# Gated cross-attention with a quantised feed-forward: one projection behind the transposes, copies ahead of the norm chains, and a new deal of the last group

## The chip, the cores and the metric

The kernel runs on one core of a Trainium2 chip. The metric is the device time in microseconds (us) of one execution. The engines are TensorE (PE), VectorE (DVE), ScalarE (ACT), GpSimd (POOL) and the queue of SyncE (SP), each of which works through its own list of instructions in order; they wait for one another only through semaphores.

## The reference

16 sequences of 128 tokens, width 256, attend to 16 contexts of 128 tokens and width 512, with 16 heads of 64 and one null key and value; a gated, quantised feed-forward of width 768 follows. All is float32.

```python
x = x + tanh(g_xattn[0]) * xattn(layernorm(x), ctx, Wq, Wkv, null_kv, Wout, ln_scale, ln_bias)
x = x + tanh(g_ffn[0]) * ffn(layernorm(x), w_gate, w_up, w_down)

def xattn(x, context, ...):      # q = x Wq / 8, k and v = context Wkv, with nk and nv ahead
    attn = softmax(q k^T)
    out = layernorm(attn v Wout) * ln_scale + ln_bias
def ffn(x, ...):                 # weights in 4 bits by blocks of 32, activations in 16 bits
    up, gate = act_qdq(x w_up^T), act_qdq(x w_gate^T)
    gate = act_qdq(gate * fixed_qdq_u16(sigmoid(gate)))
    return act_qdq(gate * up) w_down^T
```

`act_qdq` scales by the largest absolute value of the whole tensor, so the feed-forward's passes meet at global maxima.

## The kernel before, in words

The attention goes through eight groups of two sequences. Group 0 is written out, groups 1 to 5 are one loop, group 6 (`penult`) and group 7 (`final`) are written out. In a group the 8 chunks of 128 query and key columns make four pairs p = 0 to 3 (`NP` = 4). A pair has two halves h (the two heads of a chunk). For each pair:

- TensorE (L696 to L728): `scores(g, p+1)`; then the units that the plan puts beside pair p; `prob_transposes(g, p, 0 and 1)`; `values(g, p-1)`. At the group's end come `scores(g+1, 0)`, `values(g, 3)`, and the plan's tail.
- ScalarE: `exps(g, p+1, h)`, four exponentials and a small one, which wait for VectorE's maxima of that half; the copies of the units out of PSUM (`split`); `out_high(g, p-2)`, the high part of `oT`.
- VectorE: `out_low(g, p-2)`; `maxima(g, p+1, h)`; `inverse_sums(g, p+1, 0)`; the work `beside(p)`; `inverse_sums(g, p+1, 1)`; its part of the units; `prob_copy(g, p, h)`, the copies of the transposed probabilities into `pT`.
- GpSimd: multiplies the probabilities of pair p+1 by the inverse sums (`normalise`), and at p = 2 adds a bias to `xr`.

A *unit* is one bank's worth of projection for the next group. `Qn` is query and key chunk n (6 matmuls of `xnT` and 12 of `ctxT`, 256 columns each), `X` the transposes of the normalised `xa` (4), `Vbh` a value projection (12 matmuls of 512 columns), `W` the output projection (48), `Fn` transposes of the feed-forward's weights, `C` a split of the context. Units use banks 6 and 7 in turn. So a unit waits until the unit two places before it has been read:

```python
if pos >= 2:
    unit_read(g, pos - 2)
```

Which unit stands beside which pair is a table: `PLAN` (groups 0 to 5), `PLAN_PENULT` and `PLAN_FINAL`. The scores of pair p+1 use the bank into which the transposes of pair p-1 went, so they wait for VectorE's copy of that (`pt_copied`, L665 and on). Scores and maxima of one pair have one bank per half.

`beside(p)` (L1366) holds VectorE's other work: at p = 0 the inverse root and the final normalisation of the output of the group before (`attention_rstd`, `attention_norm`, result `y`); at p = 1 the LayerNorm of `x` for the group after the next (`ln_stats`, `ln_rstd`, `ln_apply`), whose result `xa` the unit X transposes; at p = 2 the statistics of `y`, at p = 3 its range; in group 0 the feed-forward's weights (`weight_scales`, `weight_integers`, `weight_values`), in group 6 `weight_values(2)`. An inverse root is 11 small instructions, each waiting for the one before.

The queue of SyncE, in `group_dma(g)`: loads `xa` and `craw`, waits for `y` and stores it in `x2_scratch`, loads `xr`. Behind the last group's it waits for the unit Q7 and the stores, and loads all 14 stored rows into `x2all`, which the feed-forward starts from.

Of the kernel before, what the change touches and what calls it, by code (L numbers as in the profile page):

```python
# [72 lines left out]
def gated_cross_attention_ffn(nc, x, ctx, g_xattn, g_ffn, Wq, Wkv, null_kv, Wout, ln_scale, ln_bias,  # L73
                              w_gate, w_up, w_down, out):
    B, S, D = x.shape
    C = ctx.shape[1] * ctx.shape[2]
# [25 lines left out]
    PLAN = ([["Q0", "Q1", "Q2"], ["Q3", "Q4", "Q5"], ["Q6", "Q7", "X"], ["V00", "V10"]], [],  # L102
            ["V01", "V11", "C", "W"])
    PLAN_PENULT = ([["Q0", "Q1"], ["Q2", "Q3"], ["Q4", "Q5"], ["V00", "V10"]], [], ["W"])
    PLAN_FINAL = ([["Q6", "Q7"], ["V01", "V11"], [], ["F0", "F1"]], ["F2", "F3", "F4"],
                  ["F5", "F6", "F7", "F8", "W"])
    BODY, PENULT, FINAL = ([u for part in slots + [mid, tail] for u in part if u != "C"]
# [62 lines left out]
    with keep:  # L170
# [163 lines left out]

        x2all_in, xaffine, xi_vector, xi_scalar = sem("x2all_in"), sem("xaffine"), sem("xi_vector"), sem("xi_scalar")
# [160 lines left out]
        def _(sp):  # L496
# [35 lines left out]
            group_dma(NG - 1)  # L532

            sp.wait_ge(unit_done, units(NG - 1)[1] + FINAL.index("Q7") + 1)
            sp.wait_ge(x2_out, 16 * (NG - 1))
            sp.dma_start(x2all[:, 0:(NG - 1) * GB, :], x2_t[:, 0:(NG - 1) * GB, :]).then_inc(x2all_in, 16)
# [31 lines left out]
        def _(pe):  # L568
# [134 lines left out]
            def group(g):  # L703
# [9 lines left out]
                for p in range(NP):  # L713
                    if p + 1 < NP:
                        scores(g, p + 1)
                    run(slots[p])
                    for h in range(2):
                        prob_transposes(g, p, h)
                    if p:
                        values(g, p - 1)  # L720
                if not (isinstance(g, int) and g == NG - 1):
                    scores(g + 1, 0)
# [98 lines left out]
        def _(act):  # L821
# [70 lines left out]
            def group(g):  # L892
# [12 lines left out]
                for p in range(NP):  # L905
                    if p >= 2:
                        out_high(g, p - 2)
                    if p + 1 < NP:
                        exps(g, p + 1, 0)
                    run(slots[p][:1])  # L910
                    if p + 1 < NP:
                        exps(g, p + 1, 1)
                    run(slots[p][1:])
                out_high(g, NP - 2)
# [27 lines left out]
            def x_normalise(t):  # L942
                last_pair = t == NT // 2 - 1
                if t == 0:
                    act.wait_ge(x2all_in, 16)
                if t == 0 or last_pair:
                    act.wait_ge(xaffine, 2 if last_pair else 1)
# [135 lines left out]
        def _(dve):  # L1083
# [266 lines left out]
            def group(g):  # L1350
# [4 lines left out]
                def run(part):  # L1355
                    nonlocal pos
                    for u in part:
# [5 lines left out]
                        if u == "F8":  # L1363
                            dve.wait_ge(x2_stats, 2 * (NG - 1) - 1)
# [5 lines left out]
                def beside(p):  # L1370
# [8 lines left out]
                    if p == 2 and not first:  # L1379
                        x2_statistics(g - 1, y[:, :, :])  # L1380
                    if p == 3 and not first and not final:
# [7 lines left out]
                    if first and p == 3:  # L1389
                        weight_values(1)  # L1390
                        weight_scales(2)
                    if penult and p == 1:
                        weight_values(2)

                for p in range(NP):
                    if p >= 2:
                        out_low(g, p - 2)
                    if p + 1 < NP:
                        for h in range(2):
                            maxima(g, p + 1, h)  # L1400
                        inverse_sums(g, p + 1, 0)
# [347 lines left out]
```

## Time and profile before

| | before |
|---|---|
| median of 3 runs (lowest, highest) | 587.47 us (586.0, 589.77) |
| profiled execution: its time, its span | 587.8 us, 585.7 us |
| busy: PE, PEld, DVE, ACT, POOL | 519.4 (89%), 460.1 (79%), 425.0 (73%), 315.3 (54%), 127.4 (22%) us |
| mean granted TensorE clock | 0.968 |
| group 0 first scores of pair 1 / group 1 / group 6 / group 7 / first transposes of the feed-forward | 48.07 / 98.93 / 342.71 / 385.76 / 430.65 us |
| PE's scores waiting for DVE's `pT` | 13.9 us, 8 times |
| PE's W in group 6 waiting for DVE's `oT` | 0.91 us |
| group 1, DVE: statistics of `y` (123.02 to 124.38), range of `y` | 1.4 us, 1.2 us |
| the load of `x2all` issued; 1792 KB, median from issue to landing | 396.74 us; 7.4 us |

How to read it: the busy times are sums over the span, for a page of the profile whose slices show PE at nine tenths or more in nearly all of the attention (the first 430 us). Idle time of an engine that is not the bound costs nothing. DVE's 73% is an average over chains of small instructions that wait for each other and long ones that do not.

### The profile page before, as it was taken

The numbers are of one execution on the slowest core, as the hardware profiler recorded it, in microseconds if no ns is written. First come the engines' busy times: TensorE is split into PE (matmuls) and PEld (weight loads), VectorE is DVE, ScalarE is ACT, GpSimd is POOL, SyncE is SP. The second block draws the span as 40 slices with busy tenths as digits, with TensorE's granted clock in tenths as the row PEclk, the third lists the DMA queues.
The fourth block names the chain that finished last, engine by engine and source line by source line (L and its number), as shares of the span: only waits on it lengthen the run. The fifth ranks groups of instructions, "written<-read, shape, count | busy, mean of one in ns | idle before, by whom it ended". The sixth has DMA issues, their size and how long they took to land. (4 is left out here: it accounts for less than half of the span.)

```text
span 585.7 us, 11010 instructions
## 1 busy us (share of the span) xinstructions
PE 519.4 (89%) x3932; PEld 460.1 (79%) x3932; DVE 425.0 (73%) x1080; ACT 315.3 (54%) x967; POOL 127.4 (22%) x129
## 2 busy tenths in 40 slices
PE   2988999999999999999999989979688999807897
PEld 1977979888898988988889888868566878704797
DVE  4678796765766576576577666665784888999896
ACT  3744523643463443364346335342668659989992
POOL 3011212221130121122113114122103108940000
PEclk9999999999999999999999998997898999957999
DMA  7922001100200110110020001005000100010033
GB/s 261 358 100 73 1 1 53 40 1 1 90 0 0 54 36 0 53 36 0 0 90 0 0 1 37 1 1 163 2 18 2 35 1 1 2 36 1 1 99 117
DMA packets 18478, 25.86 MB, mean 44 GB/s; under 512 B 1216, under 2 KB 15808, under 8 KB 18448
## 3 DMA queue, kind: packets, MB, share of 16 engines
q1 hardware_dynamic: 18192, 25.17, 12.7%
q0 software_dynamic: 256, 0.30, 0.2%
q8 instruction: 18, 0.29, 0.2%
q14 instruction: 12, 0.10, 0.1%
HBM read 21.27 MB, written 4.19 MB: 43 GB/s over the span
## 5 line engine op out<-in xcount | busy, mean ns | idle before, releaser
L855 ACT ACTIVATE probs<-bank,nmax 128x128 f32<-128x128 f32 x256 | 91.2, 383 | 113.8 <-DVE nmax L1225 113.8
L1661 POOL TENSOR_TENSOR probs<-probs,rinv 128x512 f32<-128x512 f32 x64 | 70.8, 1106 | 327.6 <-DVE rinv L1233 327.6
L622 PE MATMUL bank<-wv,ctxT 128*128 128x512 f32 x384 | 95.8, 405 | 1.5 <-DVE v L1149 1.5
L614 PE MATMUL bank<-ctxT,wk 128*128 128x256 f32 x672 | 90.1, 284 | 0.1
L622 PEld LDWEIGHTS bank<-wv,ctxT 128*128 128x128 f32 x384 | 72.4, 192 | 20.7 <-issue 2.5
L614 PEld LDWEIGHTS bank<-ctxT,wk 128*128 128x128 f32 x672 | 84.8, 191 | 0.3 <-DVE ctxT L1089 0.3
L863 ACT ACTIVATE oT<-bank,ncol 128x512 fp32r<-128x512 f32 x32 | 22.1, 690 | 70.4 <-PE bank L694 70.4
L855 ACT ACTIVATION_READ_ACCUMULATOR probs<-bank,nmax 128x1 f32 x256 | 56.9, 222 | 0.0
L614 PE MATMUL bank<-xnT,wq 128*128 128x256 f32 x336 | 51.8, 290 | 0.6 <-DVE v L1149 0.6
L670 PE MATMUL bank<-qk 64*128 64x128 f32 x512 | 38.1, 289 | 13.9 <-DVE pT L1237 13.9
L654 PE MATMUL bank<-wout,oT 128*128 128x256 f32 x384 | 47.4, 282 | 1.7 <-DVE oT L1242 0.9
L654 PEld LDWEIGHTS bank<-wout,oT 128*128 128x128 f32 x384 | 46.7, 188 | 2.9 <-DVE oT L1242 1.1
L1221 DVE TENSOR_REDUCE nmax<-bank 128x4 f32<-128x512 f32 x64 | 43.8, 684 | 6.3 <-PE bank L670 6.3
L670 PEld LDWEIGHTS bank<-qk 64*128 64x128 f32 x512 | 31.9, 191 | 19.8 <-DVE pT L1237 17.0
L614 PEld LDWEIGHTS bank<-xnT,wq 128*128 128x128 f32 x336 | 44.0, 190 | 3.4 <-DVE v L1149 0.7
L1237 DVE COPY pT<-bank 128x512 f32<-128x512 f32 x64 | 40.8, 679 | 0.0
L1242 DVE SCALAR_TENSOR_TENSOR oT<-bank,ncol,oT 128x512 fp32r<-128x512 f32 x32 | 24.0, 749 | 22.8 <-ACT oT L863 22.7
L800 PE MATMUL bank<-wd,oI 128*128 128x256 f32 x288 | 35.5, 284 | 2.7 <-DVE oI L1089 2.6
L800 PEld LDWEIGHTS bank<-wd,oI 128*128 128x128 f32 x288 | 34.8, 192 | 3.7 <-DVE oI L1089 3.7
L694 PE MATMUL bank<-pT,v 128*64 128x128 f32 x512 | 35.5, 281 | 1.4 <-DVE pT L1237 1.4
L1149 DVE TENSOR_TENSOR v<-bank,nvb 128x512 f32<-128x512 f32 x32 | 21.9, 689 | 20.1 <-PE bank L622 19.9
L781 PE MATMUL bank<-xT,wg 128*128 128x512 f32 x144 | 34.8, 404 | 1.9 <-DVE xT L1089 1.9
(170 smaller groups left out, 898.0 us busy)
## 6 DMA issues: line engine op xcount, KB each, us to landing
craw<-in_ctx SPq DMA_DIRECT2D x8, 512.0 KB, 3.5
stage<-in_L_xattn_Wkv SPq DMA_DIRECT2D x8, 512.0 KB, 11.8
xa<-in_x SPq DMA_DIRECT2D x8, 256.0 KB, 2.7
xr<-in_x SPq DMA_DIRECT2D x8, 256.0 KB, 2.7
x_scratch<-y SPq DMA_DIRECT2D x7, 256.0 KB, 2.2
x2all<-x_scratch SPq DMA_DIRECT2D x1, 1792.0 KB, 7.4
xres<-x_scratch SPq DMA_DIRECT2D x6, 256.0 KB, 2.9
out<-yout SPq DMA_DIRECT2D x6, 256.0 KB, 2.2
```

The lines of the kernel that those rows point to most:

```text
L614: last = mm(bk[:, n * TG:(n + 1) * TG], wt[a][:, k, f], act_t[b][:, k, :], start=(k == 0 and i == 0), stop=(k == kk - 1 and i == len(TERMS ...
L622: last = mm(bk[:, :], ctxT[a][:, k, b * S:(b + 1) * S], wv[w][:, k, h * 512:(h + 1) * 512], start=(k == 0 and i == 0), stop=(k == KC - 1 a ...
L654: last = mm(o, oT[a][:, k, b * S:(b + 1) * S], wout[w][:, k, :], start=(k == 0 and i == 0), stop=(k == KF - 1 and i == len(TERMS) - 1))
L670: last = mm(score_bank[p % 2][h][:, u * S:(u + 1) * S], qk[rows, c, b, :], qk[rows, c, GB + b, :], start=True, stop=True)
L694: last = mm(value_bank(p)[rows, u * S:(u + 1) * S], v[:, b, c, rows], pT[:, p % 2, h, u, :], start=True, stop=True)
L781: last = mm(bk[:, :], (wg, wu)[m][a][:, k, j * P:(j + 1) * P], xT[w][:, k, tg * 512:(tg + 1) * 512], start=(k == 0 and i == 0), stop=(k == ...
L800: last = mm(bank[tg % 2 * 4 + t][:, 0:D], oI[a][:, tg % 2, j, t * P:(t + 1) * P], wd[w][:, j, :], start=(j == 0 and i == 0), stop=(j == KI ...
L855: nc.scalar.activation(probs[:, p % 2, h, u, :], score_bank[p % 2][h][:, u * S:(u + 1) * S], ACT.Exp, bias=nmax[:, p % 2, h, u:u + 1], acc ...
L1221: V.tensor_reduce(nmax[:, p % 2, h, :], score_bank[p % 2][h][:, :].rearrange("p (u s) -> p u s", s=S), AX.X, ALU.max, negate=True).then_in ...
L1237: V.tensor_copy(pT[:, p % 2, h, :, :], transposed(p, h)[:, :].rearrange("p (u s) -> p u s", u=4)).then_inc(pt_copied, 1)
L1242: V.scalar_tensor_tensor(out=oT[1][:, 2 * p:2 * p + 2, :], in0=value_bank(p)[:, :].rearrange("p (c t) -> p c t", t=TG), scalar=ncol[:, 1:2 ...
L1661: G.tensor_tensor(probs[:, p % 2, h, :, :], probs[:, p % 2, h, :, :], rinv[:, p % 2, h, :].rearrange("p (u o) -> p u o", o=1).to_broadcast ...
```

## The change

The plan's slots become pairs: units ahead of a pair's transposes, and units behind its values. In groups 0 to 5 Q2 goes behind pair 0's transposes, in group 6 Q1, in group 7 Q7; in group 7 V01 goes behind pair 1's and V11 ahead of pair 2's. ScalarE reads `oT` of pair p-1 at the end of pair p instead of p-2 at the start. VectorE's order in a pair becomes: maxima, units ahead, copies of `pT`, both inverse sums, `out_low(p-1)`, units behind, `beside(p)`. The range of `y` moves from p = 3 to p = 2; in group 7 the statistics of `y` move behind F8. `weight_integers(2)` moves from group 0 to group 6, `weight_scales(2)` into its place, `weight_values(1)` ahead of pair 3's units. SyncE loads the rows of groups 0 to 5 into `x2all` ahead of group 7's own transfers, and those of group 6 behind them, with a semaphore of its own.

```diff
-    PLAN = ([["Q0", "Q1", "Q2"], ["Q3", "Q4", "Q5"], ["Q6", "Q7", "X"], ["V00", "V10"]], [],
+    PLAN = ([(["Q0", "Q1"], ["Q2"]), (["Q3", "Q4", "Q5"], []), (["Q6", "Q7", "X"], []), (["V00", "V10"], [])], [],
             ["V01", "V11", "C", "W"])
-    PLAN_PENULT = ([["Q0", "Q1"], ["Q2", "Q3"], ["Q4", "Q5"], ["V00", "V10"]], [], ["W"])
-    PLAN_FINAL = ([["Q6", "Q7"], ["V01", "V11"], [], ["F0", "F1"]], ["F2", "F3", "F4"],
+    PLAN_PENULT = ([(["Q0"], ["Q1"]), (["Q2", "Q3"], []), (["Q4", "Q5"], []), (["V00", "V10"], [])], [], ["W"])
+    PLAN_FINAL = ([(["Q6"], ["Q7"]), ([], ["V01"]), (["V11"], []), (["F0", "F1"], [])], ["F2", "F3", "F4"],
                   ["F5", "F6", "F7", "F8", "W"])
...
             group_dma(NG - 2)
+            def all_back(g, end, landed):
+                sp.wait_ge(x2_out, 16 * end)
+                sp.dma_start(x2all[:, g * GB:end * GB, :], x2_t[:, g * GB:end * GB, :]).then_inc(landed, 16)
+
+            sp.wait_ge(unit_done, units(NG - 1)[1] + FINAL.index("Q7") + 1)
+            all_back(0, NG - 2, x2all_in)
             group_dma(NG - 1)
-            sp.wait_ge(unit_done, units(NG - 1)[1] + FINAL.index("Q7") + 1)
-            sp.wait_ge(x2_out, 16 * (NG - 1))
-            sp.dma_start(x2all[:, 0:(NG - 1) * GB, :], x2_t[:, 0:(NG - 1) * GB, :]).then_inc(x2all_in, 16)
+            all_back(NG - 2, NG - 1, x2all_late)
...
-                    run(slots[p])
+                    ahead, behind = slots[p]
+                    run(ahead)
                     for h in range(2):
                         prob_transposes(g, p, h)
                     if p:
                         values(g, p - 1)
+                    run(behind)
...
-                    if p >= 2:
-                        out_high(g, p - 2)
+                    ahead, behind = slots[p]
                     if p + 1 < NP:
                         exps(g, p + 1, 0)
-                    run(slots[p][:1])
+                    run(ahead[:1])
                     if p + 1 < NP:
                         exps(g, p + 1, 1)
-                    run(slots[p][1:])
-                out_high(g, NP - 2)
+                    run(ahead[1:])
+                    if p:
+                        out_high(g, p - 1)
+                    run(behind)
...
                         if u == "F8":
+                            x2_statistics(g - 1, y[:, :, :])
...
-                    if p == 2 and not first:
+                    if p == 2 and not first and not final:
                         x2_statistics(g - 1, y[:, :, :])
-                    if p == 3 and not first and not final:
                         x2_range(g - 1, y[:, :, :])
...
-                    if first and p == 3:
-                        weight_values(1)
-                        weight_scales(2)
                     if penult and p == 1:
+                        weight_integers(2)
                         weight_values(2)
...
-                    if p >= 2:
-                        out_low(g, p - 2)
+                    ahead, behind = slots[p]
                     if p + 1 < NP:
                         for h in range(2):
                             maxima(g, p + 1, h)
-                        inverse_sums(g, p + 1, 0)
-                    beside(p)
-                    if p + 1 < NP:
-                        inverse_sums(g, p + 1, 1)
-                    run(slots[p])
+                    if first and p == 3:
+                        weight_values(1)
+                    run(ahead)
                     for h in range(2):
                         prob_copy(g, p, h)
-                out_low(g, NP - 2)
+                    if p + 1 < NP:
+                        for h in range(2):
+                            inverse_sums(g, p + 1, h)
+                    if p:
+                        out_low(g, p - 1)
+                    run(behind)
+                    beside(p)
...
-                    weight_integers(2)
+                    weight_scales(2)
```

The line numbers of the change are higher by 5 on TensorE and by 10 on VectorE, so old L614 is new L619 and old L1221 is new L1231.

First place: TensorE, group 0, pair 0. L614 (new L619) are the two parts of a Q unit, L681 (L686) the transposes of the probabilities, L670 (L675) the scores of the next pair but one. Before:

```order
L670 MATMUL bank<-qk 128x128 x8
L614 MATMUL bank<-xnT,wq 128x256 x6
L614 MATMUL bank<-ctxT,wk 128x256 x12
L614 MATMUL bank<-xnT,wq 128x256 x6
L614 MATMUL bank<-ctxT,wk 128x256 x12
L614 MATMUL bank<-xnT,wq 128x256 x6
L614 MATMUL bank<-ctxT,wk 128x256 x12
L681 MATMUL bank<-ident,probs 128x128 x8
L670 MATMUL bank<-qk 128x128 x8
```

And of the change:

```order
L675 MATMUL bank<-qk 128x128 x8
L619 MATMUL bank<-xnT,wq 128x256 x6
L619 MATMUL bank<-ctxT,wk 128x256 x12
L619 MATMUL bank<-xnT,wq 128x256 x6
L619 MATMUL bank<-ctxT,wk 128x256 x12
L686 MATMUL bank<-ident,probs 128x128 x8
L619 MATMUL bank<-xnT,wq 128x256 x6
L619 MATMUL bank<-ctxT,wk 128x256 x12
L675 MATMUL bank<-qk 128x128 x8
```

The third unit, Q2, stands between the transposes and the scores. The other pairs keep their order on TensorE.

Second place: VectorE, group 0, pair 1, where the chain of `ln_stats`, `ln_rstd` and `ln_apply` begins (BN_STATS of `xa`); `nmax` are the maxima of pair 2, `rowsum` and `rinv` its inverse sums. Before:

```order
L1221 TENSOR_REDUCE nmax<-bank 128x4
L1225 TENSOR_SCALAR nmax<-nmax 128x4
L1221 TENSOR_REDUCE nmax<-bank 128x4
L1225 TENSOR_SCALAR nmax<-nmax 128x4
L1230 TENSOR_TENSOR rowsum<-rowsum,null_exp 128x4
L1233 RECIPROCAL rinv<-rowsum 128x4
L1122 BN_STATS bn<-xa 128x6 x2
L1110 MEMSET pause 128x1
```

And of the change, from the copies of pair 1 on:

```order
L1247 COPY pT<-bank 128x512 x2
L1240 TENSOR_TENSOR rowsum<-rowsum,null_exp 128x4
L1243 RECIPROCAL rinv<-rowsum 128x4
L1240 TENSOR_TENSOR rowsum<-rowsum,null_exp 128x4
L1243 RECIPROCAL rinv<-rowsum 128x4
L1252 SCALAR_TENSOR_TENSOR oT<-bank,ncol,oT 128x512
L1132 BN_STATS bn<-xa 128x6 x2
L1120 MEMSET pause 128x1
```

The chain has moved from behind the first inverse sum to behind the copies, both sums and `oT`.

Third place: VectorE, the end of the same chain. What followed its last instruction (`xa`) before:

```order
L1102 SCALAR_TENSOR_TENSOR rs<-rs 128x2
L1138 TENSOR_SCALAR xa<-xa,mv,rs 128x256 x2
L1230 TENSOR_TENSOR rowsum<-rowsum,null_exp 128x4
L1233 RECIPROCAL rinv<-rowsum 128x4
L1237 COPY pT<-bank 128x512 x2
L1242 SCALAR_TENSOR_TENSOR oT<-bank,ncol,oT 128x512
L1221 TENSOR_REDUCE nmax<-bank 128x4
L1225 TENSOR_SCALAR nmax<-nmax 128x4
```

And now:

```order
L1112 SCALAR_TENSOR_TENSOR rs<-rs 128x2
L1148 TENSOR_SCALAR xa<-xa,mv,rs 128x256 x2
L1231 TENSOR_REDUCE nmax<-bank 128x4
L1235 TENSOR_SCALAR nmax<-nmax 128x4
L1231 TENSOR_REDUCE nmax<-bank 128x4
L1235 TENSOR_SCALAR nmax<-nmax 128x4
L1099 TENSOR_TENSOR xnT<-bank,xnT 128x512
```

The copies stood between the chain and the maxima of the pair after the next; now the chain stands directly ahead of those maxima.

## Rows read from the trace of the kernel before

**Rows 1.** Timeline of TensorE (start us, us, engine, line, operation, tiles); last row: waits

```profile
98.93 1.16 PE L670 MATMUL bank<-qk 64*128 64x128 f32 x16
...
342.71 1.16 PE L670 MATMUL bank<-qk 64*128 64x128 f32 x16
...
PE bank L670 <- DVE pT L1237: 13.9, 8, 3.2
```

**Rows 2.** Timeline of all engines, pairs 1 and 2 of group 2

```profile
159.05 0.69 DVE L1221 TENSOR_REDUCE nmax<-bank 128x4 f32<-128x512 f32 x1 [0.67 <-PE bank L670]
...
160.06 0.37 ACT L855 ACTIVATE probs<-bank,nmax 128x128 f32<-128x128 f32 x1 [3.57 <-DVE nmax L1225]
...
161.80 0.49 ACT L829 ACTIVATE qk<-bank,nk_neg 128x256 f32<-128x256 f32 x1
...
161.99 0.75 DVE L1122 BATCH_NORM_STATS2 bn<-xa 128x6 f32<-128x256 f32 x2
...
165.44 1.03 PE L681 MATMUL bank<-ident,probs 128*128 128x128 f32 x8
...
165.89 0.15 DVE L1230 TENSOR_TENSOR rowsum<-rowsum,null_exp 128x4 f32<-128x4 f32 x1
...
166.18 1.26 DVE L1237 COPY pT<-bank 128x512 f32<-128x512 f32 x2
...
167.55 0.69 ACT L863 ACTIVATE oT<-bank,ncol 128x512 fp32r<-128x512 f32 x1 [1.16 <-PE bank L694]
168.27 0.75 DVE L1242 SCALAR_TENSOR_TENSOR oT<-bank,ncol,oT 128x512 fp32r<-128x512 f32 x1 [0.83 <-ACT oT L863]
...
168.52 0.98 PE L614 MATMUL bank<-xnT,wq 128*128 128x256 f32 x6
...
172.91 0.60 PE L632 MATMUL bank<-ident,xa 128*128 128x128 f32 x4
```

**Rows 3.** Timeline, pair 0 of group 2; last row: line L1096, ns least/median/most

```profile
152.93 0.14 DVE L1095 TENSOR_SCALAR rs<-mv 128x2 f32<-128x2 f32 x1
153.09 1.04 POOL L1661 TENSOR_TENSOR probs<-probs,rinv 128x512 f32<-128x512 f32 x1 [10.71 <-DVE rinv L1233]
153.10 1.05 DVE L1096 TENSOR_SCALAR rs<-rs 128x2 int32<-128x2 int32 x1
...
156.79 0.16 DVE L1230 TENSOR_TENSOR rowsum<-rowsum,null_exp 128x4 f32<-128x4 f32 x1
...
L1096 DVE TENSOR_SCALAR rs<-rs x15: 169/172/1057, 4.7 to 390.8; 128x2 int32<-128x2 int32 x15
```

**Rows 4.** Tile fraw, its instructions on VectorE, ns least/median/most

```profile
L1252 DVE TENSOR_REDUCE fs<-fraw x3: 1744/1748/1752, 46.5 to 81.4; 128x48 f32<-128x1536 f32 x3
...
L1266 DVE TENSOR_TENSOR fraw<-fint,fs x3: 1728/1748/2480, 55.3 to 356.5; 128x1536 f32<-128x1536 int16 x3
```

**Rows 5.** Timeline of TensorE, groups 6, 7; last row: stages, clock third from last

```profile
354.73 2.74 PE L614 MATMUL bank<-ctxT,wk 128*128 128x256 f32 x12
...
358.02 1.58 PE L614 MATMUL bank<-ctxT,wk 128*128 128x256 f32 x12
...
368.90 5.84 PE L622 MATMUL bank<-wv,ctxT 128*128 128x512 f32 x24
...
395.41 2.08 PE L670 MATMUL bank<-qk 64*128 64x128 f32 x16 [3.15 <-DVE pT L1237]
397.42 7.78 PE L622 MATMUL bank<-wv,ctxT 128*128 128x512 f32 x24
...
354.00:355.00 1.00, 1.00 (x7) 1.00 (x6) 0.97 (x3) 0.40 (x3) 0.00 (x0) 0.50 0.34 108
```

**Rows 6.** Timeline of TensorE, group 0 and group 7

```profile
86.44 1.09 PE L694 MATMUL bank<-pT,v 128*64 128x128 f32 x16 [1.38 <-DVE pT L1237]
...
385.76 1.16 PE L670 MATMUL bank<-qk 64*128 64x128 f32 x16
...
414.88 1.58 PE L694 MATMUL bank<-pT,v 128*64 128x128 f32 x16
```

More of the change, by code:

```diff
@@ L97, in gated_cross_attention_ffn @@
     PRO_BEFORE = {2: 1, 4: 1, 5: 1, 6: 2, 7: 1, 8: 1, 9: 1}
-    PLAN = ([["Q0", "Q1", "Q2"], ["Q3", "Q4", "Q5"], ["Q6", "Q7", "X"], ["V00", "V10"]], [],
+    PLAN = ([(["Q0", "Q1"], ["Q2"]), (["Q3", "Q4", "Q5"], []), (["Q6", "Q7", "X"], []), (["V00", "V10"], [])], [],
             ["V01", "V11", "C", "W"])
-    PLAN_PENULT = ([["Q0", "Q1"], ["Q2", "Q3"], ["Q4", "Q5"], ["V00", "V10"]], [], ["W"])
-    PLAN_FINAL = ([["Q6", "Q7"], ["V01", "V11"], [], ["F0", "F1"]], ["F2", "F3", "F4"],
+    PLAN_PENULT = ([(["Q0"], ["Q1"]), (["Q2", "Q3"], []), (["Q4", "Q5"], []), (["V00", "V10"], [])], [], ["W"])
+    PLAN_FINAL = ([(["Q6"], ["Q7"]), ([], ["V01"]), (["V11"], []), (["F0", "F1"], [])], ["F2", "F3", "F4"],
                   ["F5", "F6", "F7", "F8", "W"])
-    BODY, PENULT, FINAL = ([u for part in slots + [mid, tail] for u in part if u != "C"]
+    BODY, PENULT, FINAL = ([u for part in [v for slot in slots for v in slot] + [mid, tail] for u in part if u != "C"]
                            for slots, mid, tail in (PLAN, PLAN_PENULT, PLAN_FINAL))
@@ L333, in gated_cross_attention_ffn @@
         gm_t, gm_1, scale_ready = sem("gm_t"), sem("gm_1"), sem("scale_ready")
+        x2all_late = sem("x2all_late")
         x2all_in, xaffine, xi_vector, xi_scalar = sem("x2all_in"), sem("xaffine"), sem("xi_vector"), sem("xi_scalar")
@@ L945, in x_normalise @@
                     act.wait_ge(x2all_in, 16)
+                if t == NT // 2 - 2:
+                    act.wait_ge(x2all_late, 16)
                 if t == 0 or last_pair:
```

## The prediction

> **What bounds the kernel now.** I read the tenths of the span first: TensorE is busy in nine tenths or more of nearly every slice of the attention, so a change there pays only where TensorE stands still, and costs only where it makes TensorE stand still. Groups 1 to 5 take (342.71 - 98.93) / 5 = 48.8 us each [rows 1]. Then the waits: TensorE's scores wait 13.9 us in eight waits for VectorE's copies `pT` [rows 1]. Two of the eight are 3.2 (group 6, the longest [rows 1]) and 3.15 us (group 7 [rows 5]); the other six, one in each of groups 0 to 5, share 7.5, so 1.25 each. All stand at the same place: the transposes of pair 0 are done, but VectorE is inside the norm chain of the group before, and the copies stand behind it. The two long waits have a second cost. Behind each, TensorE's granted clock is 0.50 (1.2 of 2.4 GHz; one row of group 6 stands for them): twelve matmuls take 2.74 us where they take 1.58, and 24 matmuls of V take 7.78 where they take 5.84 [rows 5]. With the six matmuls ahead of the twelve and the slow scores, that is a loss of about 1.6 and of 2.8 us. The waits of 1.25 leave the clock at 1.00.
>
> The reader should also see what is *not* waited for. TensorE takes projections through two banks in turn, so every projection waits until the one two places before it has been copied out by ScalarE. ScalarE does `exps(p+1, 0)` ahead of the first copy of each pair, and those exponentials wait for VectorE's maxima. So VectorE's maxima of pair p+1 are the head of a chain to the third projection of that pair. In the kernel before they come right behind the scores, and the chain has slack.
>
> **The change, part by part.**
>
> *1. Q2 behind the transposes of pair 0 (Q1 in group 6, Q7 in group 7), copies ahead of the norm chain.* This does what it says. TensorE has 2.2 us of work while VectorE copies, and the copies come at once. The wait at the scores goes: 1.25 in each of groups 0 to 5. The transposes are only asked for 2.2 us sooner, and GpSimd has normalised those probabilities long before.
>
> *2. The norm chains now stand at a pair's end, just ahead of the next pair's maxima.* This is the part that decides. I place it on the clock of pair 1, T = 0 at its transposes [rows 2]. VectorE's first copy can begin at about 0.6 (half of 0.97 us of transposes and 0.1 for the signal, an estimate), and two take 1.2 to the next start. Sums and reciprocals of the next pair, 2 x 0.29 (165.89 to 166.18): 2.4. ScalarE's `oT` comes at 167.55 - 165.44 = 2.1, VectorE's 0.7 later and itself takes 0.7: 3.5. Then the chain of LayerNorm 1 (161.99 to 165.89): 3.9, so VectorE is free at 7.4. The scores of pair 3 were done at about 3.1, so the maxima are 4.3 us late. From the start of the maxima the exponentials come 1.0 later (159.05, 160.06), and the first projection has been copied out 162.29 - 160.06 = 2.2 after that, so TensorE may go on 3.3 after the maxima began: 10.7. TensorE itself reaches that place, the transposes X (their bank is that of Q6), at 172.91 - 165.44 = 7.5. **New wait at X: 3.2 us.**
>
> The same for pair 0 with the chain of the group before (`attention_rstd`, `attention_norm`), which took 156.79 - 152.93 = 3.9 [rows 3]. No `oT` stands there: chain from 2.4 to 6.3, third projection allowed at 9.6. TensorE reaches it at 0.97 + 1.1 + 3 x 2.2 = 8.7 (a projection is half of 168.52 to 172.91 [rows 2]). New wait at Q5: 0.9.
>
> *3. The chains now meet GpSimd.* The chain of rows 3 holds one instruction, L1096, of 1.05 us that elsewhere takes 0.17 (the median of 15) [rows 3]; it ends with GpSimd's multiplication beside it. Now the sums of both halves stand just ahead of the chain, so GpSimd runs two multiplications of 1.04 back to back, in pair 1 the addition to `xr` of 1.3 behind them, while VectorE wants to start L1095 and L1096. Two bounds. If nothing blocks, the chain of pair 0 is 0.9 shorter (3.0) and the wait at Q5 is 0. If everything of this kind blocks until GpSimd is through, the chain of pair 0 starts at 4.3 and ends at 7.2 (wait 1.8), and that of pair 1 loses 0.9 (wait 4.1). I take the second, as the one measured case of this very instruction blocked fully.
> The Trainium skill, "SBUF — State Buffer", section "SBUF: two separate sides", says the same as a rule: the port pair that VectorE and GpSimd share is an exclusive lock for a whole instruction, taken by VectorE for two-port modes and for two inputs from SBUF. By that rule the sum is that of the second bound; without it, that of the first. The trace agrees for L1096 alone.
>
> Per group of 1 to 5: +1.8 + 4.1 - 1.25 = +4.6 us (low bound: 0 + 3.2 - 1.25 = +2.0). Five groups: **+23** (low +10).
> Pairs 2 and 3 stay covered: the statistics and range of `y` (2.6 us in the table) end before V10 does, and the copies of pair 3 end about half a microsecond before the values want them.
>
> *4. Group 0.* Pair 0 has `weight_integers` and `weight_values`, 2 x 1.75 (of `weight_integers` no row is shown, it takes as long as the 1748 ns of L1266, the median) [rows 4], in the chain's place: 4.3 + 3.5 = 7.8, allowed 11.1 against 8.7, wait 2.4 (low 0.5). Pair 1: 4.1 (3.2). Before pair 3's copies stand now `weight_scales(1)` (2.5: the 1.75 of L1252 [rows 4] and two small ones), `weight_integers(1)` and `weight_values(1)`, 6.0 in all where the other groups have 2.6. The copies then end at about 14.0 after X, and the values want them at 11.2: they wait 2.9. `weight_scales(2)` goes to where `weight_integers(2)` was, under V11, and costs nothing; uncovered it would be 2.5. Gone are 1.25 and the 1.38 at the last values [rows 6]. Together **+6.8** (low +4.0).
>
> *5. Group 6* (43.05 us, from 342.71 to 385.76). Gone: 3.2, 0.9 at the last W and 1.6 of clock. New: pair 1 carries `weight_integers(2)` as well as `weight_values(2)`, 3.5 us that begin behind GpSimd's `xr`, and V00 waits for the copy of Q4 (allowed 25.1 us after the group's first scores, reached at 21.5: 3.6, low 2.8); W waits 1.2 for `oT` of pair 3. **-0.9** (low -1.7).
>
> *6. Group 7.* With no second pair of V ahead of pair 1's transposes, with no wait of 3.15 and no slow clock, the values of pair 2 (414.88, 29.1 after 385.76 [rows 6]) come at about 23.2. Behind them the F units run in the same order as before, but the statistics of `y` (1.4) have moved behind F8, where VectorE was idle 0.4 only: +1.0. **-4.9.** The load of the stored rows in two parts is hidden: the first part is asked for at 7 us of this group, the values that need it come some 30 us later; `xr` now queues behind 1.5 MB, which takes some 6 us, and GpSimd wants it only at 16.
>
> *7. The clock.* Both waits of over 3 us that the trace has were followed by the half clock, at 1.6 and 2.8 us of loss [rows 5]. Groups 0 to 6 now have one wait of 3.2 to 4.1 each, with V right behind it, where nothing else hides a slower TensorE. Seven times 2.15 (their mean): **+15** (low 0: one wait of 3 more or less just misses; high 7 x 2.8 = 20).
>
> Sum: 23 + 6.8 - 0.9 - 4.9 + 15 = **+39**. The profiled execution's span is 585.7, its time 587.8, the median of the runs 587.5; so about 626 us.
>
> **The rivals.**
> *Lock, but no fall of the clock:* +24, 612 us. For it: the waits of 1.25 to 1.4 left the clock alone, and 3.15 is the shortest that did not. Chance 0.10.
> *Fall of the clock, no or little lock:* waits of 3.2 at X, 0.9 or less at Q5: +10 + 4.0 - 1.7 - 4.9 = +7, and 7 x 1.6 to 2.15 for the clock, +19 to +22: about 607. Chance 0.17. Neither: 595. Chance 0.05.
> *The other side: faster.* If the maxima are not late where it matters, all waits that the change aims at go and none comes: 6 x 1.25 + 1.4, 5 in group 6, 4.9 in group 7: -19, 569 us. It is decided in pair 1: VectorE must be free by 7.5 - 3.3 = 4.2 us after its transposes began, and I have it free at 7.4 to 8.3. For it would speak only that the chain lay elsewhere; the order's rows put it between `oT` and the maxima. Chance 0.05. *No change within 1%:* the new waits are half of what I make them and the clock holds. Chance 0.03.
> The main case has 0.60.
>
> **Numbers.** Likeliest 626. Range 601 to 636: the upper end is the lock with the larger clock loss, 24 + 20 = +44, with some 4 for what I have not seen; the lower takes in the unlocked case and half of the one without either. About 1% (6 us) is what a measurement of this kernel can tell. Faster by over 1%: 0.05; within: 0.04; slower: 0.91.
>
> **What would show it.** In the changed kernel's trace: no wait at the scores of pair 1 to 2 for `pT`; a wait at the X transposes of every group for ScalarE's `qk`, of 3.2 to 4.1 us; ScalarE's `probs` waiting longer for `nmax`; L1105 or L1106 (the old L1095, L1096) of over a microsecond; a granted clock of 0.5 behind X; groups of 55 us, not 48.8. I am wrong if TensorE runs through X, or if the groups are under 49 us; then VectorE had time that my placing did not see.

## The result and the profile after

The change made the kernel slower: 620.3 us (median, 619.6 to 620.8), against 588.6 of before in the same rounds; the ratio is 1.054, with a 95% interval of 1.050 to 1.059. The profiled execution's span is 617.8 us. The forecast was 626 with a range of 601 to 636.

| us | before | after | difference |
|---|---|---|---|
| start to the first scores of pair 1, group 0 | 48.1 | 47.7 | -0.4 |
| group 0 | 50.9 | 56.7 | +5.8 |
| groups 1 to 5 | 243.8 | 275.6 | +31.8 |
| group 6 | 43.1 | 43.2 | +0.2 |
| group 7 | 44.9 | 39.9 | -5.0 |
| feed-forward to the end | 155.0 | 154.7 | -0.4 |
| span | 585.7 | 617.8 | +32.1 |

The waits of the changed kernel (who waited for whom: total, times, longest). PE's scores no longer wait for `pT` in groups 0 to 6; the 13.9 us of [rows 1] have shrunk to one wait of 0.3 in group 7. In their place TensorE waits for ScalarE's copies `qk` ahead of X (L637) and of the third projection of pair 1 (L619, the unit Q5), and ScalarE's exponentials wait 148 us for the maxima where they waited 114:

```profile
ACT probs L862 <- DVE nmax L1235: 148.3, 32, 7.6
...
PE bank L637 <- ACT qk L836: 23.8, 6, 4.0
...
PE bank L619 <- ACT qk L836: 8.9, 6, 1.7
```

The timeline of TensorE in group 1 (start, us, line, tiles, then the idle time ahead and its releaser); L686 are the transposes of the probabilities, L675 the scores, L699 the values:

```profile
112.93 1.16 PE L675 MATMUL bank<-qk 64*128 64x128 f32 x16
...
120.28 0.97 PE L619 MATMUL bank<-xnT,wq 128*128 128x256 f32 x6 [1.71 <-ACT qk L836]
...
122.52 1.04 PE L686 MATMUL bank<-ident,probs 128*128 128x128 f32 x8
...
134.14 1.11 PE L637 MATMUL bank<-ident,xa 128*128 128x128 f32 x4 [3.98 <-ACT qk L836]
...
136.88 1.98 PE L699 MATMUL bank<-pT,v 128*64 128x128 f32 x16
...
144.81 1.03 PE L686 MATMUL bank<-ident,probs 128*128 128x128 f32 x8
```

Scores of pair 2 at 112.93 follow Q2 with no wait: that part works. The wait at Q5 is 1.71 (1.51 in groups 2 to 5), that at X 3.98 in all five, as [rows 2] and the order let one work out. Behind X the matmuls take longer: `values` 1.98 against 1.09. From X to the transposes of pair 3 it is 144.81 - 134.14 = 10.7 us in group 1 and 9.7 to 9.8 in groups 2 to 5. The kernel before took 8.1, from X at 172.91 [rows 2] to the transposes in its timeline of TensorE:

```profile
181.02 1.04 PE L681 MATMUL bank<-ident,probs 128*128 128x128 f32 x8
```

The timeline of all engines at pair 0, then at pair 1 of the same group. It shows both chains in their new place, and GpSimd beside them:

```profile
112.13 2.04 POOL L1672 TENSOR_TENSOR probs<-probs,rinv 128x512 f32<-128x512 f32 x2 [13.15 <-DVE rinv L1243]
...
112.23 0.96 DVE L1105 TENSOR_SCALAR rs<-mv 128x2 f32<-128x2 f32 x1
...
113.23 0.96 DVE L1106 TENSOR_SCALAR rs<-rs 128x2 int32<-128x2 int32 x1
...
116.99 0.68 DVE L1231 TENSOR_REDUCE nmax<-bank 128x4 f32<-128x512 f32 x1
```

```profile
125.35 0.75 DVE L1252 SCALAR_TENSOR_TENSOR oT<-bank,ncol,oT 128x512 fp32r<-128x512 f32 x1 [0.36 <-ACT oT L870]
...
126.02 0.74 DVE L1132 BATCH_NORM_STATS2 bn<-xa 128x6 f32<-128x256 f32 x2
...
126.80 1.29 POOL L1684 TENSOR_TENSOR xr<-xr,gb 128x512 f32<-128x512 f32 x1
...
127.08 1.03 DVE L1105 TENSOR_SCALAR rs<-mv 128x2 f32<-128x2 f32 x1
...
130.12 0.73 DVE L1148 TENSOR_SCALAR xa<-xa,mv,rs 128x256 f32<-128x256 f32 x2
130.77 0.68 DVE L1231 TENSOR_REDUCE nmax<-bank 128x4 f32<-128x512 f32 x1
```

In pair 0 L1105 and L1106 take 0.96 us each, under two multiplications of GpSimd back to back; in pair 1 L1105 takes 1.03, until the addition to `xr` is over. No semaphore stands between them: the text ahead of the result has the engines wait for one another only through semaphores, and this is a wait without one. The maxima follow the chain at once, and 3.4 us after they begin TensorE may take X.

The stages of one microsecond around that wait (the last three figures are the granted clock, the DMA share and GB/s):

```profile
131.00:132.00 1.00, 0.00 (x0) 0.00 (x0) 0.97 (x3) 0.23 (x1) 0.00 (x0) 1.00 0.00 0
...
133.00:134.00 1.00, 0.00 (x0) 0.00 (x0) 0.00 (x0) 1.00 (x6) 0.00 (x0) 0.50 0.00 0
...
137.00:138.00 1.00, 1.00 (x10) 1.00 (x12) 1.00 (x3) 0.00 (x0) 0.00 (x0) 0.50 0.00 0
...
140.00:141.00 1.00, 1.00 (x6) 0.82 (x5) 1.00 (x4) 0.00 (x0) 0.94 (x1) 1.00 0.00 0
```

The clock falls from 1.00 (2.4 GHz) to 0.50 (1.2 GHz) inside the wait and is back at 1.00 some six microseconds after X has begun, in group 1.

### The profile page after: what moved, and what is told of

It reads as the page before. It is cut to its first block and busy times, and to the rows that moved or that the text cites. A ratio compares the mean times of both kernels' runs of the same rounds, so it can differ in the third digit from the quotient of the medians.

```text
span 617.8 us, 11011 instructions
## 1 busy us (share of the span) xinstructions
PE 530.0 (86%) x3932; PEld 468.0 (76%) x3932; DVE 433.5 (70%) x1080; ACT 314.8 (51%) x967; POOL 125.7 (20%) x129
## 5 line engine op out<-in xcount | busy, mean ns | idle before, releaser
L1672 POOL TENSOR_TENSOR probs<-probs,rinv 128x512 f32<-128x512 f32 x64 | 68.9, 1089 | 361.6 <-DVE rinv L1243 361.6
L619 PE MATMUL bank<-ctxT,wk 128*128 128x256 f32 x672 | 89.0, 282 | 0.1
L619 PEld LDWEIGHTS bank<-ctxT,wk 128*128 128x128 f32 x672 | 83.6, 188 | 0.3 <-DVE ctxT L1099 0.3
L619 PE MATMUL bank<-xnT,wq 128*128 128x256 f32 x336 | 52.5, 292 | 9.5 <-ACT qk L836 8.9
L619 PEld LDWEIGHTS bank<-xnT,wq 128*128 128x128 f32 x336 | 43.4, 188 | 13.4 <-ACT qk L836 10.2
L1231 DVE TENSOR_REDUCE nmax<-bank 128x4 f32<-128x512 f32 x64 | 43.7, 683 | 0.0
L699 PE MATMUL bank<-pT,v 128*64 128x128 f32 x512 | 39.8, 304 | 1.2 <-DVE pT L1247 1.2
L686 PE MATMUL bank<-ident,probs 128*128 128x128 f32 x256 | 38.7, 300 | 2.2 <-POOL probs L1672 2.1
L807 PEld LDWEIGHTS bank<-wd,oI 128*128 128x128 f32 x288 | 36.1, 199 | 2.4 <-DVE oI L1099 2.4
L675 PE MATMUL bank<-qk 64*128 64x128 f32 x512 | 37.2, 285 | 0.3 <-DVE pT L1247 0.3
L699 PEld LDWEIGHTS bank<-pT,v 128*64 128x64 f32 x512 | 31.5, 152 | 7.3 <-issue 5.3
L686 PEld LDWEIGHTS bank<-ident,probs 128*128 128x128 f32 x256 | 33.3, 155 | 4.1 <-POOL probs L1672 2.9
```

What stands on the lines that cost most here:

```text
L619: last = mm(bk[:, n * TG:(n + 1) * TG], wt[a][:, k, f], act_t[b][:, k, :], start=(k == 0 and i == 0), stop=(k == kk - 1 and i == len(TERMS ...
L675: last = mm(score_bank[p % 2][h][:, u * S:(u + 1) * S], qk[rows, c, b, :], qk[rows, c, GB + b, :], start=True, stop=True)
L686: last = nc.tensor.transpose(pt[:, u * P:(u + 1) * P], probs[:, p % 2, h, u, :], ident[:, :])
L699: last = mm(value_bank(p)[rows, u * S:(u + 1) * S], v[:, b, c, rows], pT[:, p % 2, h, u, :], start=True, stop=True)
L807: last = mm(bank[tg % 2 * 4 + t][:, 0:D], oI[a][:, tg % 2, j, t * P:(t + 1) * P], wd[w][:, j, :], start=(j == 0 and i == 0), stop=(j == KI ...
L1231: V.tensor_reduce(nmax[:, p % 2, h, :], score_bank[p % 2][h][:, :].rearrange("p (u s) -> p u s", s=S), AX.X, ALU.max, negate=True).then_in ...
```

## The experiments

All ratios are against the kernel before, run in the same rounds (587 to 588 us). The median of the changed kernel is 620.3. Group times are from the profiled executions: from the first scores of a group to those of the next.

**1. The chain back in its old place.** In the changed kernel VectorE's loop over the pairs becomes:

```diff
+                    if p + 1 < NP:
+                        inverse_sums(g, p + 1, 0)
+                    beside(p)
+                    if p + 1 < NP:
+                        inverse_sums(g, p + 1, 1)
                     if first and p == 3:
                         weight_values(1)
                     run(ahead)
                     for h in range(2):
                         prob_copy(g, p, h)
-                    if p + 1 < NP:
-                        for h in range(2):
-                            inverse_sums(g, p + 1, h)
                     if p:
                         out_low(g, p - 1)
                     run(behind)
-                    beside(p)
```

> The changed kernel with one thing undone: VectorE does beside(p) where the kernel before has it, between the two inverse sums and ahead of the copies; all else (plans, oT, units behind, rows in two parts) stays. Theory A (the norm chain just ahead of the next pair's maxima is the whole loss): no wait at X and at the third projection of pair 1, clock 1.00 in the loop, and what the deal was worth comes out: groups 1 to 5 at 48.8 - 1.25 = 47.5 us, group 7 near 40; about 588 - 19 = 569 to 573 us. Rival B (the loss is from ScalarE reading oT at the pair's end, or from the units behind): the waits stay and it is 610 or more.

Measured: 582.3 us, ratio 0.992 (0.990 to 0.995). So 38 us, all of the loss, hang on the place of the chain and of the sums with it, and Rival B is out. But the figure of theory A is missed by 9 to 13 us: the gain that was to come out did not. The rows of TensorE and VectorE in group 1, pair 0, say why:

```profile
106.39 1.29 DVE L1247 COPY pT<-bank 128x512 f32<-128x512 f32 x2
...
107.14 1.16 PE L675 MATMUL bank<-qk 64*128 64x128 f32 x16 [1.35 <-DVE pT L1247]
```

The wait at the scores is as long as before (1.24 in groups 2 to 5). With the chain ahead of it the copy begins when the chain is done, and TensorE comes to the scores at the same time whether Q2 stands ahead of the transposes or behind them. Groups 1 to 5 are 48.7 us each, as in the kernel before. With the chain ahead of the copies the projection behind the transposes buys nothing there. The waits of 3.25 in group 6 and 3.15 in group 7 for `pT` are back as well, so group 7 is 43.4 us and not near 40.

**2. The sums behind the chain, so that GpSimd is idle during it.**

```diff
-                    if p + 1 < NP:
-                        for h in range(2):
-                            inverse_sums(g, p + 1, h)
                     if p:
                         out_low(g, p - 1)
                     run(behind)
                     beside(p)
+                    if p + 1 < NP:
+                        for h in range(2):
+                            inverse_sums(g, p + 1, h)
```

> The changed kernel with the two inverse sums moved from ahead of beside(p) to behind it, so GpSimd does not multiply while VectorE runs the chain; VectorE's work ahead of the next maxima is the same. Theory A (the chain's lateness, of which the locked port is about 0.9 to 1.9 us per chain): the two instructions of the inverse root fall from 0.96 and 1.03 to 0.17 us, the wait at X from 3.98 to about 3.1, that at the third projection of pair 1 from 1.5 to 0; 5 x (0.9 + 1.5) = 12 less, about 607 us, and lower by up to 2 per group where the clock no longer falls. Rival B (the port does not matter, the waits are set elsewhere): 620 as the changed kernel.

Measured: 618.5 us, ratio 1.055 (1.052 to 1.059); as good as nothing. The two instructions do what theory A says, the sum is far off. Group 2, pair 1:

```profile
181.67 0.17 DVE L1105 TENSOR_SCALAR rs<-mv 128x2 f32<-128x2 f32 x1
181.87 0.17 DVE L1106 TENSOR_SCALAR rs<-rs 128x2 int32<-128x2 int32 x1
...
184.93 2.04 POOL L1672 TENSOR_TENSOR probs<-probs,rinv 128x512 f32<-128x512 f32 x2 [11.49 <-DVE rinv L1243]
...
185.04 0.69 DVE L1231 TENSOR_REDUCE nmax<-bank 128x4 f32<-128x512 f32 x1
...
188.47 0.65 PE L637 MATMUL bank<-ident,xa 128*128 128x128 f32 x4 [3.74 <-ACT qk L836]
```

L1105 and L1106 take 0.17, in all 15 places. So the 0.96 to 1.03 of the changed kernel were GpSimd's doing. The wait at Q5 fell from 1.51 to nothing (0.18 in group 1), as reckoned. That at X fell only from 3.98 to 3.74: in pair 1 the sums had been free, under the wait for ScalarE's `oT`, and now stand in the path (0.55), and GpSimd's multiplication meets the maxima's second steps instead (0.24 and 0.37 us where 0.17 is usual). Groups 1 to 5 are 5.7 us shorter in all, and group 6 is 1.5 shorter: V00 no longer waits there. But the late sums make the transposes wait for GpSimd (2.09 and 1.95 in group 7), and groups 0 and 7 are 2.7 and 3.3 us longer. So nearly all of it is gone again.

**3. TensorE kept busy in the wait at X.** Sixteen matmuls into a bank that nobody needs there; their results are not used.

```diff
+                if kind == "X" and not isinstance(g, str):
+                    pe.wait_ge(norm_done, 2 * (g * NP + 2) + 2)
+                    for _ in range(16):
+                        mm(bank[1][:, :], wk[0][:, 0, 0:P], wk[0][:, 0, 0:512], start=True, stop=True)
                 if pos >= 2:
                     unit_read(g, pos - 2)
```

> The changed kernel with 16 matmuls of 512 columns into a bank whose content is no longer needed, put on TensorE just ahead of the wait at X in groups 0 to 5 (about 3.5 us of work in a wait of 4 us; the matmuls' results are not used). Theory A (the half clock behind X is a cost of its own): the granted clock stays 1.00 behind X, the stretch from X to the transposes of pair 3 falls from 10.7 to 8.1 us, 6 x 2.2 = 13 less, about 607 us. Rival B (the stretch is slow for other reasons, or the slower TensorE only fills waits that are there anyway): 620 us, with a clock of 1.00.

Measured: 610.0 us, ratio 1.043 (1.037 to 1.048): 10.3 less than the changed kernel by the medians (one of the four runs took 615.5). TensorE in group 2, and the last values of group 0:

```profile
184.71 3.82 PE L589 MATMUL bank<-wk 128*128 128x512 f32 x16
188.87 0.65 PE L641 MATMUL bank<-ident,xa 128*128 128x128 f32 x4 [0.34 <-ACT qk L840]
...
191.35 5.85 PE L631 MATMUL bank<-wv,ctxT 128*128 128x512 f32 x24
197.03 1.03 PE L690 MATMUL bank<-ident,probs 128*128 128x128 f32 x8
```

```profile
91.65 1.85 PE L703 MATMUL bank<-pT,v 128*64 128x128 f32 x16 [2.75 <-DVE pT L1251]
```

X comes at the same moment of the group, but the way from X to the transposes of pair 3 is 197.03 - 188.87 = 8.2 us, what it was before, and the stages of this stretch have a clock of 1.00. Groups 1 to 5 are 53.4 us each, not 55.1. So the clock costs 1.8 us per group there, apart from the wait itself: 8.8 in the five, not the 11 expected. The 2.2 us per group were read off group 1 alone. Group 0 gains nothing, it is 1.5 us longer: the last values now wait 2.75 for the copies, not 1.15. The slow TensorE of the changed kernel had hidden 1.6 us of that wait, and behind the longer wait the clock falls to 0.50 at a new place (the values take 1.85 us). Group 6, which the edit does not touch, is 1.5 us shorter, since the clock stayed at 1.00 behind its V00. So the edit itself is worth about 7 of the 10 us.

**4. VectorE's and ScalarE's order alone.** Q2 (in group 6 Q1) is ahead of the transposes again.

```diff
-    PLAN = ([(["Q0", "Q1"], ["Q2"]), ...
+    PLAN = ([(["Q0", "Q1", "Q2"], []), ...
-    PLAN_PENULT = ([(["Q0"], ["Q1"]), ...
+    PLAN_PENULT = ([(["Q0", "Q1"], []), ...
```

> The changed kernel without the projection behind pair 0's transposes in groups 0 to 6 (Q2, in group 6 Q1, ahead of them again); VectorE's and ScalarE's new order stays. Theory A: at pair 0 TensorE now comes to the third projection of pair 1 2.2 us sooner after the transposes while VectorE is as late as before, so the wait there grows from 1.5 to about 3.3 and 0.4 appears at the scores: 6 groups x about 2.2, and a second fall of the clock in each at up to 2: 633 to 645 us. Rival B (the projection behind the transposes was the harmful part): at or below 612 us.

Measured: 645.9 us, ratio 1.102 (1.099 to 1.104), just above theory A's upper end. Group 2:

```profile
178.24 1.16 PE L675 MATMUL bank<-qk 64*128 64x128 f32 x16 [0.35 <-DVE pT L1247]
...
187.09 1.65 PE L619 MATMUL bank<-xnT,wq 128*128 128x256 f32 x6 [3.22 <-ACT qk L836]
...
203.29 1.11 PE L637 MATMUL bank<-ident,xa 128*128 128x128 f32 x4 [3.82 <-ACT qk L836]
```

The scores wait 0.35 and the third projection 3.22, as placed; that wait is followed by a slow clock too (1.65 us for six matmuls that take 0.98). With the chains at a pair's end the projection behind the transposes is worth 645.9 - 620.3 = 26 us.

**5. The two chains apart.** In the changed kernel the chain of pair 1 alone goes behind the maxima of pair 2 (ahead of the units and the copies of pair 1); that of pair 0 stays last.

```diff
-                    if p == 1 and feeds(g):
-                        ln_stats(g + 2)
-                        ln_rstd()
-                        ln_apply()
...
                     if first and p == 3:
                         weight_values(1)
+                    if p == 1 and feeds(g):
+                        ln_stats(g + 2)
+                        ln_rstd()
+                        ln_apply()
                     run(ahead)
```

> The changed kernel with only the chain of pair 1 (ln_stats, ln_rstd, ln_apply) moved from the pair's end to behind the maxima of pair 2, ahead of pair 1's copies; the chain of pair 0 stays last. It parts the two chains' prices. Theory A: the wait at X (3.98) goes and with it the fall of the clock (2.4), the wait at the third projection of pair 1 (1.5) stays: 5 x 6.4 + 5 = 37 less, 583 to 586 us. Rival B (pair 1's chain then makes the copies late, and the wait moves to the scores of pair 3): 595 us or more.

Measured: 588.0 us, ratio 1.001 (0.999 to 1.003). Group 2:

```profile
166.01 0.97 PE L619 MATMUL bank<-xnT,wq 128*128 128x256 f32 x6 [1.51 <-ACT qk L836]
...
170.24 1.16 PE L675 MATMUL bank<-qk 64*128 64x128 f32 x16
```

No wait at X, none at the scores; 1.51 at the third projection stays. Groups 1 to 5 are (346.89 - 100.97) / 5 = 49.2 us, 5.9 less than in the changed kernel: 4.0 of wait, which leaves 1.9 for the clock. Moving this one chain in groups 0 to 5 takes back all of the 32 us that the change costs; with pair 0's chain still in place, groups 1 to 5 are 0.4 us longer than in the kernel before. The last 2 to 5 us over the expected are mostly group 0, whose last values wait 2.05 and are followed by a clock of 0.50, and slow matmuls in groups 6 and 7.

**6. The stored rows in one load.** In the changed kernel the load of all 14 rows stands behind `group_dma(NG - 1)` again, and ScalarE waits for the one semaphore.

```diff
     # SyncE
-            sp.wait_ge(unit_done, units(NG - 1)[1] + FINAL.index("Q7") + 1)
-            all_back(0, NG - 2, x2all_in)
             group_dma(NG - 1)
-            all_back(NG - 2, NG - 1, x2all_late)
+            sp.wait_ge(unit_done, units(NG - 1)[1] + FINAL.index("Q7") + 1)
+            all_back(0, NG - 1, x2all_in)
...
     # ScalarE
-                if t == NT // 2 - 2:
-                    act.wait_ge(x2all_late, 16)
```

> The changed kernel with the stored rows loaded in one part again, behind group 7's own transfers, as in the kernel before. Theory A (the load is hidden either way): 620 us, as the changed kernel, within 1 us, ScalarE's first normalisation not waiting for it. Rival B (one load comes late, or two parts delay xr): a difference of 2 us or more, with a wait of ScalarE for x2all or of GpSimd for xr.

Measured: 619.6 us, ratio 1.057 (1.053 to 1.061); its runs of 618.5 to 622.6 us enclose the changed kernel's 620.3. Nobody waits for either load: ScalarE's first normalisation waits 2.0 us for VectorE's `fa` in both. The two parts are hidden, and buy nothing either.

**7. The norm work spread over the stretches where VectorE is idle.** This is built from the above. In groups 0 to 5 only the statistics of `x` stand at the end of pair 0, and a new `under(p)` stands behind the maxima of pair 2:

```diff
-                    if p == 0 and not first:
+                    if p == 0 and not feeds(g):
                         attention_rstd(g - 1)
                         attention_norm(g - 1, y)
...
-                    if p == 1 and feeds(g):
+                    if p == 0 and feeds(g):
                         ln_stats(g + 2)
-                        ln_rstd()
-                        ln_apply()
...
-                    if first and p == 0:
-                        weight_integers(0)
-                        weight_values(0)
...
-                        weight_integers(2)
...
+                def under(p):
+                    if p == 1 and first:
+                        weight_integers(0)
+                        weight_values(0)
+                    if p == 1 and feeds(g):
+                        if not first:
+                            attention_rstd(g - 1)
+                            attention_norm(g - 1, y)
+                        ln_rstd()
+                        ln_apply()
...
                         for h in range(2):
                             maxima(g, p + 1, h)
-                    if first and p == 3:
-                        weight_values(1)
+                    under(p)
                     run(ahead)
...
                 if first:
+                    weight_values(1)
                     weight_scales(2)
+                    weight_integers(2)
```

> The changed kernel with its projection behind the transposes and its copies ahead, but the norm work spread over the stretches in which VectorE is idle: in groups 0 to 5 the statistics of x alone at the end of pair 0 (1.1 us), attention_rstd, attention_norm, ln_rstd and ln_apply (or the weights' work of group 0) behind the maxima of pair 2 and ahead of the copies of pair 1 (7.5 us in a stretch of 7.1); weight_values(1) and weight_integers(2) at the end of group 0. Theory A (what costs is only that maxima come late; a chain beside the projections is free): no wait at the scores, at X or at the third projection, clock 1.00; groups 1 to 5 at 47.5 us, group 6 at 38.5, group 7 at 39.9: 567 to 571 us, under both kernels. Rival B (there is no room: the copies of pair 1 now come late, and the wait goes to the scores of pair 3): 580 to 590 us.

Measured: 570.0 us, ratio 0.971 (0.968 to 0.974). It beats both kernels: 18 us under the one before, 50 under the change. Group 2, all engines, from the statistics of `x` on:

```profile
153.09 0.75 DVE L1132 BATCH_NORM_STATS2 bn<-xa 128x6 f32<-128x256 f32 x2
...
155.00 0.69 DVE L1231 TENSOR_REDUCE nmax<-bank 128x4 f32<-128x512 f32 x1 [0.87 <-PE bank L675]
...
156.60 0.16 DVE L1105 TENSOR_SCALAR rs<-mv 128x2 f32<-128x2 f32 x1
...
161.74 0.74 DVE L1148 TENSOR_SCALAR xa<-xa,mv,rs 128x256 f32<-128x256 f32 x2
...
162.39 1.28 DVE L1247 COPY pT<-bank 128x512 f32<-128x512 f32 x2
...
163.40 1.16 PE L675 MATMUL bank<-qk 64*128 64x128 f32 x16
```

Maxima at 155.00, the two chains from 156.60 on, and still the copies begin at 162.39, 1.0 us after the transposes began at 161.40; the scores of pair 3 do not wait. Both chains take their 0.17 us for L1105 and L1106, since GpSimd's multiplications are over by then. TensorE has not one wait from 97.77 to 334.51, the beginnings of groups 1 and 6:

```profile
97.77 1.16 PE L675 MATMUL bank<-qk 64*128 64x128 f32 x16
...
334.51 1.16 PE L675 MATMUL bank<-qk 64*128 64x128 f32 x16
```

That is 47.35 us per group, against 48.8 before and 55.1 in the change. The weights' work has moved too: group 6, rid of `weight_integers(2)`, is 39.9 us, not 43.2, and V00 waits 1.59 there. That part of the gain is not the norm chains'.

**8. The same, with Q2 ahead of the transposes again.**

```diff
-    PLAN = ([(["Q0", "Q1"], ["Q2"]), ...
+    PLAN = ([(["Q0", "Q1", "Q2"], []), ...
```

> e5_spread with Q2 back ahead of the transposes of pair 0 in groups 0 to 5. It prices the projection behind the transposes once no chain is late. Theory A (with the chain out of the way the copy itself is the only wait): the scores of pair 2 wait 0.4 us in each of six groups, 2.4 us over e5_spread in all. Rival B (the 2.2 us that Q2 gives are needed for the maxima too): the third projection of pair 1 waits as well, 1 us or more per group, 6 us or more over e5_spread.

Measured: 579.0 us, ratio 0.987 (0.983 to 0.991), 9 us over experiment 7. Neither theory has it quite. The stretch that the 2.2 us were needed for is the one up to the copies of pair 1:

```profile
157.31 1.16 PE L675 MATMUL bank<-qk 64*128 64x128 f32 x16 [0.35 <-DVE pT L1247]
...
167.62 1.16 PE L675 MATMUL bank<-qk 64*128 64x128 f32 x16 [0.52 <-DVE pT L1247]
```

0.35 at the scores of pair 2 was expected. The 0.52 at those of pair 3 comes of VectorE's work of 7.5 us (the maxima counted in) that no longer fits: the maxima now begin 2.2 us after the scores, at 159.48, where they began 1.2 after them in experiment 7. Groups 1 to 5 are 48.7 us, 1.4 over experiment 7, of which these two waits show 0.9. The rest is spread over short stretches, and part of the remaining 2 us is a slow clock in group 7. So the worth of the projection behind the transposes depends on where the chains are: about 8 us here, next to nothing with the chains ahead of the copies (experiment 1), and 26 with the chains ahead of the next maxima (experiment 4).

## Why the prediction was right

The direction, the mechanism and the places of the waits came out as forecast; two sizes did not, and their errors add up. Step by step:

- *Step 1*, the wait at the scores goes: yes, in groups 0 to 6. But the rival "faster" priced this at -19 us as if the place of the maxima were all that stood against it. Experiments 1, 5 and 8 show that the price is had only where pair 0's copies are ahead of the chain and the chains are behind the maxima. Experiment 7 has both, and comes to -18; 3 of them are in group 6, where it moved the weights' work too, so the agreement with -19 is in part chance.
- *Step 2*, pair 1: X was to wait 3.2 to 4.1, it waits 3.98. The chain began 3.5 us after the transposes as placed (122.52, 126.02). Pair 0: 1.8 at the third projection; 1.71 and 1.51.
- *Step 3*, the port: L1105 or L1106 were to take over a microsecond; both took 0.96, and L1105 1.03 in pair 1. Experiment 2 confirms that this is GpSimd (0.17 without it) and that in pair 0 it makes all of the wait of 1.5 us, where the two bounds were 0 and 1.8. In pair 1 it cost 1.03 - 0.17 = 0.86 us, against the 0.9 in the sum. Experiment 2 gives only 0.24 of that back, because its edit also takes the sums out from under the wait for `oT`, where they show up as 0.55. The rule of the exclusive lock in the Trainium skill ("SBUF — State Buffer", "SBUF: two separate sides") held here: L1105 ended within 0.02 us of GpSimd's addition in pair 1.
- Groups 1 to 5: +4.6 was forecast for the waits, 1.55 + 3.98 - 1.25 = +4.3 is what the rows show (1.55 is the mean of 1.71 and four times 1.51).
- *Step 4*, group 0: this is the first term that was mis-sized, +6.8 before the clock and 5.8 with it. The third projection waited 1.14, not 2.4: VectorE's `weight_integers` took its usual 1.73 us, and GpSimd was the one that waited (two multiplications took 5.17 us); only `weight_values` took 2.48, not 1.75. The last values waited 1.15, not 2.9:

```profile
91.82 1.09 PE L699 MATMUL bank<-pT,v 128*64 128x128 f32 x16 [1.15 <-DVE pT L1247]
```

  The working added this wait and the slow clock; but the clock's loss lay ahead of the wait and used 1.6 us of it up, as experiment 3 shows (2.75 where the clock had stayed at 1.00).
- *Step 5*, group 6: V00 waited 3.41 (forecast 3.6), and the last W 0.91 as before (forecast 1.2). *Step 6*, group 7: the values of pair 2 came 446.98 - 423.24 = 23.7 us after the first scores (forecast 23.2), and the group is 5.0 us shorter (4.9). TensorE, groups 6 and 7:

```profile
404.83 7.39 PE L627 MATMUL bank<-wv,ctxT 128*128 128x512 f32 x24 [3.41 <-ACT qk L836]
...
423.24 1.16 PE L675 MATMUL bank<-qk 64*128 64x128 f32 x16
...
446.98 1.98 PE L699 MATMUL bank<-pT,v 128*64 128x128 f32 x16
...
463.14 1.26 PE L763 MATMUL bank<-ident,x2all 128*128 128x128 f32 x8
```

- *Step 7*, the clock: it fell behind X in groups 0 to 5 and behind V00 in group 6, seven times as forecast. The size is the second miss: 15 us were forecast, 2.15 each, the mean of 1.6 and 2.8. Experiment 3 prices it at 1.8 in groups 1 to 5, group 6 lost 7.39 - 5.84 = 1.55, and group 0's is hidden: about 10.5.

The forecast of +39 was 7 too high against the spans' +32.1: 3 in group 0's waits and clock, 2 in groups 1 to 5, 1 in group 6, 1 in start and feed-forward, which I had at nothing. That group 6 came within about a microsecond owes something to luck: the clock behind V00 of group 6 might as well have stayed up (experiment 3) or cost 2.5 us (experiment 5). No experiment takes the new order of group 7 back by itself.

## What to carry to other kernels

Before a chain of small dependent instructions is moved "out of the way" of one consumer, find what stands behind it in its new place: here it left the copies and came to stand ahead of the maxima, which head a longer chain through another engine (exponentials, then the first copy, then the bank of the third projection). A stretch's slack is the thing to move into: VectorE had some 7 us from the start of the maxima of pair 2 to the copies of pair 1. The maxima and 5.8 us of chains fit there at no cost in experiment 7, and at 0.5 us in experiment 8, where the maxima began a microsecond later. A wait and a slow clock that lies ahead of it must not be added; the one hides the other.

## What was not expected of the hardware

- A wait of 3.4 us on TensorE does not always bring the half clock, and shorter ones can. Ahead of V00 in group 6 the same wait was followed by 24 matmuls in 7.39 us in the changed kernel (the granted clock is 0.50 from 406 to 409 us), in 5.84, at a clock of 1.00, in experiment 3 (its timeline of TensorE):

```profile
397.40 5.84 PE L631 MATMUL bank<-wv,ctxT 128*128 128x512 f32 x24 [3.41 <-ACT qk L840]
```

  and in 8.31 in experiment 5 (the same view):

```profile
371.75 8.31 PE L627 MATMUL bank<-wv,ctxT 128*128 128x512 f32 x24 [3.43 <-ACT qk L836]
```

  Waits of 2.75 (experiment 3) and 2.05 (experiment 5) at the last values of group 0 were followed by a clock of 0.50, so 3.15, the shortest in the forecast, is not the shortest that brings it. In the same way W of group 7, behind waits of 1.1 and 0.8, takes 5.96 or 5.97 us in the kernel before, in the changed kernel and in experiments 2, 4, 6, 7 and 8, and 7.35 to 7.40 in experiments 1, 3 and 5. Such a difference of 1.4 to 2.5 us need not come from the edit.
- When two multiplications of GpSimd stand back to back, VectorE's two instructions each take 0.96 us, from 112.23 to 114.19; GpSimd's pair takes 2.04, as in experiment 7, where VectorE's L1105 and L1106 do not meet it. With a long instruction of VectorE beside them (`weight_integers`, 1.73 us, from 56.52 us on in group 0) it is GpSimd that waits; the timeline of GpSimd:

```profile
56.49 5.17 POOL L1672 TENSOR_TENSOR probs<-probs,rinv 128x512 f32<-128x512 f32 x2 [16.38 <-DVE rinv L1243]
```
